# Row maxima taken by pairs of heads, with new step orders, in an attention and feed-forward block

### Which function is being tuned?

```python
xn = _layernorm(x)
# attention
q, k, v = jnp.split(xn @ Wqkv.T, 3, axis=-1)          # then 16 heads of 32
q = q * cos + rotate_half(q) * sin
k = k * cos + rotate_half(k) * sin
scores = jnp.einsum('bhqd,bhkd->bhqk', q, k) / math.sqrt(32) + causal_mask
attn = jax.nn.softmax(scores, axis=-1)
a = jnp.einsum('bhqk,bhkd->bhqd', attn, v) @ WO.T      # heads joined again
# feed-forward, 1408 wide
g = jnp.einsum('th,ih->ti', xn, gate_w) * gate_s
u = jnp.einsum('th,ih->ti', xn, up_w) * up_s
f = jnp.einsum('ti,hi->th', jax.nn.silu(g) * u, down_w) * down_s
y = x + a + f
```

### What was edited?

The maxima of a round are taken in two steps, one for heads 0 and 1 and one for heads 2 and 3, each followed by the shift of its own two heads; `exp` of a pair waits only for the shift of its pair. The first `p_hi` of a group has a further wait, on the `p_lo` steps of the group before. The order lists of all engines are new: in them `gate` and `up` of a chunk mostly stand side by side, the last `down` of a batch stands around the last `values` of that batch, in the list of the next, and the first `project_v` of a batch stands at the end of the list of the batch before. The diff, cut to the lists of TensorE and the heads of two others, and all of the code:

```diff
 BATCH_PE = """
-    scores:0.0.0 project_v:0.0 values:-1.3.1 values:-1.3.2 project_v:0.1 scores:0.0.1 project_v:0.2 out:-1.0
-    out:-1.1 project_qk:0.1.0 out:-1.2 scores:0.0.2 project_qk:0.1.1 project_v:0.3 gate:0.0 out:-1.3 values:0.0.0
-    scores:0.1.0 gate:0.1 values:0.0.1 up:0.0 gate:0.2 values:0.0.2 up:0.1 scores:0.1.1 up:0.2 gate:0.3
-    project_qk:0.2.0 up:0.3 project_qk:0.2.1 gate:0.4 scores:0.1.2 project_qk:0.3.0 up:0.4 gate:0.5 scores:0.2.0
-    up:0.5 project_qk:0.3.1 values:0.1.0 gate:0.6 turn_x:1.0 scores:0.2.1 gate:0.7 values:0.1.1 values:0.1.2 up:0.6
-    up:0.7 gate:0.8 up:0.8 scores:0.2.2 values:0.2.0 gate:0.9 up:0.9 scores:0.3.0 gate:0.10 values:0.2.1 up:0.10
-    turn_x:1.1 scores:0.3.1 down0:0.0 turn_x:1.2 values:0.2.2 down1:0.0 turn_x:1.3 down0:0.1 down1:0.1
-    project_qk:1.0.0 scores:0.3.2 down0:0.2 project_qk:1.0.1 values:0.3.0 down1:0.2 down0:0.3 down1:0.3
+    scores:0.0.0 down0:-1.3 values:-1.3.2 down1:-1.3 project_v:0.1 scores:0.0.1 project_v:0.2 project_v:0.3
+    project_qk:0.1.0 out:-1.0 project_qk:0.1.1 scores:0.0.2 out:-1.1 out:-1.2 out:-1.3 values:0.0.0 values:0.0.1
+    scores:0.1.0 gate:0.0 up:0.0 project_qk:0.2.0 values:0.0.2 scores:0.1.1 gate:0.1 project_qk:0.2.1 up:0.1
+    gate:0.2 up:0.2 project_qk:0.3.0 scores:0.1.2 values:0.1.0 gate:0.3 up:0.3 project_qk:0.3.1 scores:0.2.0
+    values:0.1.1 gate:0.4 up:0.4 gate:0.5 values:0.1.2 up:0.5 turn_x:1.0 scores:0.2.1 gate:0.6 up:0.6 gate:0.7
+    up:0.7 values:0.2.0 gate:0.8 scores:0.2.2 up:0.8 gate:0.9 up:0.9 gate:0.10 scores:0.3.0 up:0.10 values:0.2.1
+    turn_x:1.1 down0:0.0 scores:0.3.1 turn_x:1.2 values:0.2.2 down1:0.0 turn_x:1.3 down0:0.1 values:0.3.0
+    project_qk:1.0.0 scores:0.3.2 down1:0.1 project_qk:1.0.1 down0:0.2 project_v:1.0 values:0.3.1 down1:0.2
 """
...
 BATCH_DVE = """
-    down_scale:-1.3 max:0.0.0 norm:-1.3 v_lo:0.0 p_lo:0.0.0.0 max:0.0.1 v_lo:0.1 v_lo:0.2 p_lo:0.0.0.1 add_out:-1.0
-    add_out:-1.1 rope_cos:0.1.0 rope_swap:0.1.0 p_lo:0.0.1.0 p_lo:0.0.1.1 max:0.0.2 add_out:-1.2 rope_cos:0.1.1
-    rope_swap:0.1.1 p_lo:0.0.2.0 inverse:0.0 v_lo:0.3 p_lo:0.0.2.1 times_gate:0.0 add_out:-1.3 max:0.1.0
...
+    down_scale:-1.2 max:0.0.0.0 max:0.0.0.1 norm:-1.3 p_lo:0.0.0.0 v_lo:0.0 down_scale:-1.3 p_lo:0.0.0.1 v_lo:0.1
+    max:0.0.1.0 v_lo:0.2 max:0.0.1.1 v_lo:0.3 rope_cos:0.1.0 rope_swap:0.1.0 add_out:-1.0 p_lo:0.0.1.0 p_lo:0.0.1.1
+    rope_cos:0.1.1 rope_swap:0.1.1 max:0.0.2.0 max:0.0.2.1 add_out:-1.1 add_out:-1.2 inverse:0.0 p_lo:0.0.2.0
...
 BATCH_ACT = """
-    exp:0.0.0.0 exp:0.0.0.1 v_hi:0.0 a_hi:-1.3 p_hi:0.0.0.0 v_hi:0.1 p_hi:0.0.0.1 v_hi:0.2 exp:0.0.1.0 p_hi:0.0.1.0
-    exp:0.0.1.1 p_hi:0.0.1.1 qk_hi:0.1.0 exp:0.0.2.0 p_hi:0.0.2.0 exp:0.0.2.1 v_hi:0.3 p_hi:0.0.2.1 tanh:0.0
-    qk_hi:0.1.1 tanh:0.1 exp:0.1.0.0 p_hi:0.1.0.0 h_hi:0.0 exp:0.1.0.1 tanh:0.2 p_hi:0.1.0.1 h_hi:0.1 a_hi:0.0
...
+    exp:0.0.0.0 p_hi:0.0.0.0 v_hi:0.0 exp:0.0.0.1 a_hi:-1.3 p_hi:0.0.0.1 v_hi:0.1 v_hi:0.2 exp:0.0.1.0 v_hi:0.3
+    exp:0.0.1.1 p_hi:0.0.1.0 p_hi:0.0.1.1 qk_hi:0.1.0 exp:0.0.2.0 exp:0.0.2.1 p_hi:0.0.2.0 qk_hi:0.1.1 p_hi:0.0.2.1
+    tanh:0.0 exp:0.1.0.0 exp:0.1.0.1 p_hi:0.1.0.0 p_hi:0.1.0.1 h_hi:0.0 tanh:0.1 qk_hi:0.2.0 exp:0.1.1.0
...
@@ -719,14 +720,15 @@
                 nc.vector.scalar_tensor_tensor(v[:, LO, t, :], v_bank(t), QKV_OUT, v[:, HI, t, :], ALU.mult,
                                                ALU.subtract).then_inc(v_lo, 1)
 
-            def maxima(a, r):
-                n = 3 * a + r
-                dve.wait_ge(scored, n + 1)
+            def maxima(a, r, pair):
+                n = 6 * a + 2 * r + pair
+                heads = slice(2 * pair, 2 * pair + 2)
+                dve.wait_ge(scored, 3 * a + r + 1)
                 for i, at in ROUNDS[r]:
-                    last = nc.vector.tensor_reduce(top[:, SLOT[i], :], ps_s[:, :, at:at + (i + 1) * P], AX.X, ALU.max)
+                    last = nc.vector.tensor_reduce(top[:, SLOT[i], heads], ps_s[:, heads, at:at + (i + 1) * P], AX.X, ALU.max)
                 last.then_inc(max_done, 1)
                 dve.wait_ge(max_done, n + 1)
-                nc.vector.tensor_scalar(shift_p[:, SLOTS[r], :], top[:, SLOTS[r], :], -SCORE,
+                nc.vector.tensor_scalar(shift_p[:, SLOTS[r], heads], top[:, SLOTS[r], heads], -SCORE,
                                         float(np.log(P_SCALE)), ALU.mult, ALU.add).then_inc(shift_done, 1)
 
             def inverses(a):
@@ -854,7 +856,7 @@
 
             def exp(a, r, pair):
                 n = 3 * a + r
-                act.wait_ge(shift_done, n + 1)
+                act.wait_ge(shift_done, 2 * n + pair + 1)
 
                 if r == 0:
 
@@ -872,6 +874,9 @@
                 n = 3 * a + r
                 act.wait_ge(exp_done, 2 * n + pair + 1)
                 act.wait_ge(p_turned[HI], 16 * n)
+                if r == 0 and pair == 0:
+
+                    act.wait_ge(p_lo, 2 * n)
                 heads = slice(2 * pair, 2 * pair + 2)
                 nc.scalar.activation(p_half(HI, r)[:, heads, :], probs[:, heads, 0:WIDTH[r]], ACT.Copy).then_inc(p_hi, 1)
 
```

More of the change, by code:

```diff
@@ L87 @@
     turn_x:0.0 turn_x:0.1 turn_x:0.2 turn_x:0.3 project_qk:0.0.0 w_check:g0 project_qk:0.0.1 w_check:g1
[L88 to L95, removed]
-    project_qk:1.0.0 scores:0.3.2 down0:0.2 project_qk:1.0.1 values:0.3.0 down1:0.2 down0:0.3 down1:0.3
+    project_v:0.0 project_v:0.1 project_v:0.2 scores:0.0.0 project_v:0.3 w_check:g4 w_check:g3 w_check:g5 w_check:d5
@@ new lines @@
+    w_check:g2 project_qk:0.1.0 w_check:g6 scores:0.0.1 w_check:g7 w_check:g8 w_check:g9 project_qk:0.1.1
+    w_check:g10 scores:0.0.2 values:0.0.0 project_qk:0.2.0 w_check:d0 values:0.0.1 w_check:d1 project_qk:0.2.1
+    scores:0.1.0 w_check:d2 project_qk:0.3.0 w_check:d3 values:0.0.2 w_check:d4 turn_flag scores:0.1.1 known
+    gate:0.0 up:0.0 project_qk:0.3.1 gate:0.1 up:0.1 turn_x:1.0 scores:0.1.2 gate:0.2 up:0.2 gate:0.3 up:0.3
+    values:0.1.0 values:0.1.1 scores:0.2.0 gate:0.4 up:0.4 gate:0.5 up:0.5 values:0.1.2 gate:0.6 up:0.6 scores:0.2.1
@@ L97 @@
+    gate:0.7 up:0.7 gate:0.8 up:0.8 values:0.2.0 gate:0.9 scores:0.2.2 up:0.9 gate:0.10 scores:0.3.0 up:0.10
+    values:0.2.1 turn_x:1.1 down0:0.0 down1:0.0 down0:0.1 turn_x:1.2 scores:0.3.1 values:0.2.2 down1:0.1 turn_x:1.3
+    down0:0.2 project_qk:1.0.0 down1:0.2 scores:0.3.2 project_qk:1.0.1 project_v:1.0 values:0.3.0 values:0.3.1
 """
 BATCH_PE = """
-    scores:0.0.0 project_v:0.0 values:-1.3.1 values:-1.3.2 project_v:0.1 scores:0.0.1 project_v:0.2 out:-1.0
-    out:-1.1 project_qk:0.1.0 out:-1.2 scores:0.0.2 project_qk:0.1.1 project_v:0.3 gate:0.0 out:-1.3 values:0.0.0
@@ L114 @@
[L114 to L118, removed]
@@ L124 @@
-    down_scale:0.2
+    w_lo:p1 x_lo:0.3 w_lo:g0 scales rope_cos:0.0.0 rope_swap:0.0.0 w_lo:p2 w_lo:g1 rope_cos:0.0.1 rope_swap:0.0.1
+    w_lo:g2 w_lo:p3 v_lo:0.0 w_lo:g3 w_lo:d5 v_lo:0.1 w_lo:g4 max:0.0.0.0 w_lo:g5 max:0.0.0.1 v_lo:0.2 x_stats:1.0
+    w_lo:g6 p_lo:0.0.0.0 x_stats:1.1 w_lo:g7 p_lo:0.0.0.1 w_lo:g8 max:0.0.1.0 w_lo:g9 max:0.0.1.1 rope_cos:0.1.0
+    rope_swap:0.1.0 p_lo:0.0.1.0 w_lo:g10 v_lo:0.3 rope_cos:0.1.1 rope_swap:0.1.1 p_lo:0.0.1.1 w_lo:d0 max:0.0.2.0
+    max:0.0.2.1 w_lo:d1 rope_cos:0.2.0 rope_swap:0.2.0 p_lo:0.0.2.0 inverse:0.0 w_lo:d2 p_lo:0.0.2.1 rope_cos:0.2.1
@@ new lines @@
+    rope_swap:0.2.1 w_lo:d3 max:0.1.0.0 w_lo:d4 max:0.1.0.1 lo_diag w_lo:o0 flag rope_cos:0.3.0 rope_swap:0.3.0
+    max:0.1.1.0 p_lo:0.1.0.0 p_lo:0.1.0.1 times_gate:0.0 times_up:0.0 max:0.1.1.1 rope_cos:0.3.1 rope_swap:0.3.1
+    p_lo:0.1.1.0 w_lo:o1 times_gate:0.1 times_up:0.1 p_lo:0.1.1.1 x_stats:1.2 times_gate:0.2 max:0.1.2.0
+    times_up:0.2 max:0.1.2.1 norm:0.0 times_gate:0.3 times_up:0.3 inverse:0.1 p_lo:0.1.2.0 p_lo:0.1.2.1
+    times_gate:0.4 times_up:0.4 max:0.2.0.0 max:0.2.0.1 times_gate:0.5 times_up:0.5 norm:0.1 p_lo:0.2.0.0 row
@@ new lines @@
+    times_gate:0.6 times_up:0.6 max:0.2.1.0 p_lo:0.2.0.1 times_gate:0.7 times_up:0.7 max:0.2.1.1 times_gate:0.8
+    p_lo:0.2.1.0 times_up:0.8 p_lo:0.2.1.1 max:0.2.2.0 max:0.2.2.1 times_gate:0.9 times_up:0.9 inverse:0.2
+    times_gate:0.10 times_up:0.10 x_lo:1.0 p_lo:0.2.2.0 max:0.3.0.0 x_lo:1.1 p_lo:0.2.2.1 x_stats:1.3 max:0.3.0.1
+    down_scale:0.0 p_lo:0.3.0.0 p_lo:0.3.0.1 x_lo:1.2 max:0.3.1.0 down_scale:0.1 x_lo:1.3 max:0.3.1.1 x_stats:2.0
+    x_stats:2.1 p_lo:0.3.1.0 rope_cos:1.0.0 rope_swap:1.0.0 p_lo:0.3.1.1 max:0.3.2.0 rope_cos:1.0.1 rope_swap:1.0.1
@@ L125 @@
+    max:0.3.2.1 norm:0.2 p_lo:0.3.2.0 inverse:0.3 p_lo:0.3.2.1
 """
 BATCH_DVE = """
[L127 to L130 removed]
@@ new lines @@
+    rope_cos:0.1.1 rope_swap:0.1.1 max:0.0.2.0 max:0.0.2.1 add_out:-1.1 add_out:-1.2 inverse:0.0 p_lo:0.0.2.0
+    p_lo:0.0.2.1 add_out:-1.3 max:0.1.0.0 max:0.1.0.1 times_gate:0.0 times_up:0.0 rope_cos:0.2.0 rope_swap:0.2.0
+    p_lo:0.1.0.0 max:0.1.1.0 times_gate:0.1 p_lo:0.1.0.1 max:0.1.1.1 times_up:0.1 rope_cos:0.2.1 rope_swap:0.2.1
```

(38 more changed lines are left out.)

62 lines of the change are left out of this document (25 added, 37 removed).

### What does the profiler show before the change?

One profiled execution on the slowest core, in us unless ns is written; L12 is line 12 of the kernel. 1 busy time (PEld: TensorE's weight loads), 2 busy tenths in 40 slices (PEclk: granted clock), 3 DMA queues, 4 the chain that ended last, 5 costly groups with the idle time before them and its releaser, 6 DMA issues.

```text
span 1155.0 us, 24915 instructions
## 1 busy us (share of the span) xinstructions
PE 1031.7 (89%) x9797; PEld 491.4 (43%) x9797; DVE 877.6 (76%) x1137; ACT 673.8 (58%) x1612; POOL 548.5 (47%) x451
## 2 busy tenths in 40 slices
...
GB/s 362 176 82 94 89 141 91 112 81 112 138 119 97 79 123 140 104 102 83 138 91 123 89 106 133 96 110 97 98 150 117 93 94 102 119 107 104 87 129 87
DMA packets 384854, 132.73 MB, mean 115 GB/s; under 512 B 368864, under 2 KB 368864, under 8 KB 384736
## 3 DMA queue, kind: packets, MB, share of 16 engines
...
## 4 chain that ended last, share of the span: by engine, by line
PE 50%; DVE 17%; DMA 10%; issue 9%; POOL 7%; ACT 3%; SPq 2%; DVEq 0%; POOLq 0%; ACTq 0%
PE ps_f L588 10%; PE ps_a L475 8%; DMA pT<-p_lo_s 7%; PE ps_f L605 7%; PE ps_f L562 6%; DVE p_lo_s L749 6%; PE ps_f L574 5%; DVE top L726 4%; PE ps_v L492 3%; PE ps_s L508 3%; POOL hT L973 3%; PE ps_a L492 3%; SPq L426 2%; PE ps_s L513 2%; PE ps_v L530 2%
## 5 line engine op out<-in xcount | busy, mean ns | idle before, releaser
L866 ACT ACTIVATE probs<-ps_s,shift_p 128x384 f32<-128x384 f32 (+3 forms) x512 | 262.6, 525 | 159.5 <-DVE shift_p L729 135.4
L749 DVE TENSOR_TENSOR p_lo_s<-probs,p_hi_s 128x1024 f16<-128x1024 f32 (+1 forms) x192 | 246.2, 1291 | 45.7 <-DMA pT<-p_lo_s 38.9
L726 DVE TENSOR_REDUCE top<-ps_s 128x4 f32<-128x2048 f32 (+3 forms) x128 | 187.2, 1484 | 20.8 <-PE ps_s L513 20.2
L973 POOL TENSOR_TENSOR hT<-inner,hT 128x512 f16<-128x512 f32 x88 | 118.0, 1341 | 175.2 <-ACT hT L896 174.5
L944 POOL TENSOR_TENSOR x_sin<-x_sin,rope_s 128x512 f32<-128x512 f32 x64 | 105.3, 1646 | 199.3 <-DVE x_sin L715 199.3
L562 PE MATMUL ps_f<-xT,w_all 128*128 128x512 f16 x704 | 175.2, 394 | 23.5 <-DVE inner L760 20.1
L475 PE MATMUL ps_a<-xT,w_all 128*128 128x512 f16 x768 | 184.1, 391 | 5.2 <-DVE x_sin L715 3.8
L574 PE MATMUL ps_f<-xT,w_all 128*128 128x512 f16 x704 | 166.8, 380 | 17.7 <-DVE inner L766 17.6
L876 ACT ACTIVATE p_hi_s<-probs 128x1024 f16<-128x1024 f32 (+1 forms) x192 | 172.2, 916 | 8.8 <-DMA pT<-p_hi_s 7.2
L588 PE MATMUL ps_f<-w_all,hT 128*128 128x512 f16 x640 | 152.9, 392 | 1.1 <-POOL hT L973 1.1
L475 PEld LDWEIGHTS ps_a<-xT,w_all 128*128 128x128 f16 x768 | 76.0, 100 | 98.3 <-issue 10.8
...
## 6 DMA issues: line engine op xcount, KB each, us to landing
...
pT<-p_hi_s SPq DMA_TRANSPOSE x96, 4.3
pT<-p_lo_s SPq DMA_TRANSPOSE x96, 4.3
...
```

Source lines behind the costliest of these rows:

```text
L726: last = nc.vector.tensor_reduce(top[:, SLOT[i], :], ps_s[:, :, at:at + (i + 1) * P], AX.X, ALU.max)
L749: nc.vector.tensor_tensor(p_half(LO, r)[:, heads, :], probs[:, heads, 0:WIDTH[r]], p_half(HI, r)[:, heads, :], ALU.subtract).then_inc(p_lo, 1)
L866: last = nc.scalar.activation(probs[:, h, cols], ps_s[:, h, cols], ACT.Exp, bias=shift_p[:, SLOT[i], h:h + 1], scale=SCORE, accum_out=sums ...
L973: nc.gpsimd.tensor_tensor(hT[:, :, LO, c, :], inner[:, c % 2, :].rearrange("p (t q) -> p t q", t=TILES), hT[:, :, HI, c, :], ALU.subtract) ...
```

### How fast was the old version?

| before | value |
|---|---|
| median of 3 executions | 1155.55 us (1151.12 to 1157.05) |
| the profiled execution | 1156.77 us; its span 1155.0 us |
| TensorE busy | 1031.7 us, 89% |
| VectorE busy | 877.6 us, 76% |
| ScalarE busy | 673.8 us, 58% |
| GpSimd busy | 548.5 us, 47% |
| TensorE busy in the first 60 us | 36.45 us |
| TensorE busy from 320 to 1020 us | 648.35 us of 700 |
| TensorE busy in the last 35 us | 25.16 us |
| ScalarE idle ahead of the exp instructions | 159.5 us, of which 135.4 us until VectorE's shift |
| the chain of waits that ended last | PE 50%, DVE 17%, DMA 10%, issue 9%, POOL 7%, ACT 3% |

### Did it help?

About level: a run takes 0.43% less time than it did.

With the change the kernel takes 1150.68 us (median of 20 executions, 1148.58 to 1155.58), against 1156.43 us (median of 20, 1150.25 to 1161.93) before. The ratio is 0.9957, 95% interval 0.9942 to 0.9973: faster by 0.43%, or 5.7 us. The profiled execution has a span of 1148.8 us, against 1155.0 us.

What follows compares the result with a forecast made beforehand. The prediction took TensorE to bound the kernel, busy for 1031.7 of 1155.0 us. Its sum was 1155.5 - 12 - 2 + 6, about 1147 us, with a range of 1126 to 1167 us.

Steps and rivals of the forecast that it cites:

- the term of the orders: New step orders: about 12 us saved on TensorE's waits over seven batches and about 2 us at the end.
- that of the load: VectorE's added load of 40 us: 6 us lost, as steps that TensorE waits for stand behind longer queues.
- Only its idle time can move.: TensorE: its matmuls stay as they are, so only its 123 us of idle time can change.
- The load of the pairs, 40 us on VectorE.: VectorE: 128 more reduces, about 18 us, and 96 more shifts at 0.23 us, about 22 us.
- The early exp.: ScalarE: first exp of a 2048-element round starts about 1.1 us earlier, mostly off the path that sets the end.
- 12 us and 2 us for the orders: Savings: 12 us from waits for products and exp, 2 us from last down steps filling the gap before output projection.
- 6 us for the load: Loss set against the orders' savings: a seventh of VectorE's added 40 us.
- The 12 us: TensorE's waits: a quarter of 25.3 us for products, half of 7.2 us for exp; about 10 us in 700 us.
- the waits that the forecast named: TensorE from 320 to 1020 us: 25.3 us for VectorE's two feed-forward products and 7.2 us for exp.
- The way to the other side, half of VectorE's added load.: TensorE waits for VectorE: half of the added 40 us comes through, the order gains only 8 us, time 1168 us.
- the seventh that the sum took: Share of VectorE's added 40 us expected to reach the kernel's time, 6 us.

### Why the prediction came out, and which step of it failed

The number held: 1147 us was forecast, in a range of 1126 to 1167 us, and 1150.7 us was measured. The direction was right too. The chances put 0.53 on faster by more than 0.5% and 0.24 on within 0.5%, and the measured 0.43% is the second of these. The account behind the number did not hold, and the number came out by luck: the term of the orders was off by about 40 us and that of the load by 8 us, and the largest effect had no term in the sum.

**The main cause.** The gain of 5.7 us is what is left when two losses are set against the worth of one place in VectorE's list. The maxima by pairs in the old step orders, with the two halves side by side, took 1171.2 us (ratio 1.0129 to the kernel before). The new orders with whole maxima took 1183.5 us (1.0225). Both together, but with the two halves side by side, took 1198.5 us (1.0323). The kernel after differs from that one only in that other steps of VectorE stand between the halves in 7 of the 12 rounds of a batch, and it takes 1150.7 us (0.9957). Among these steps are the products of the feed-forward part and the low half of x, for which TensorE waits, and they come half of the maxima sooner. VectorE's busy time is 953.5 us in both kernels, and the first exp differs by 0.1 us; TensorE waited 60.0 us for the first product and the low half of x with the halves side by side, and 29.7 us with the steps between them. The same was seen in a kernel that gets its early exp without pairs (maxima of every second column, then a reduce of a constant table): moving that last reduce behind the urgent steps took the ratio from 1.0198 to 0.9833.

**"Only its idle time can move."** Wrong. TensorE's idle time rose from 123.3 to 127.0 us and its busy time fell from 1031.7 to 1021.8 us, at a mean granted clock of 0.969 instead of 0.963. The clearest place is the output projection at the end: behind gaps of 3.63 and 3.00 us it began at a granted clock of 0.50 and took 13.03 us, and with the last `down` in the gap it runs at 1.00 and takes 10.53 us. The busy time moves in slower kernels as well: with the pairs alone in the old orders it was 1025.8 us at 0.969, and with the halves side by side in the new orders 1037.8 us at 0.959.

**The load of the pairs, 40 us on VectorE.** VectorE's busy time grew by 75.9 us, but not by the pairs alone: they added 51.4 us in the old orders, and the new orders with whole maxima added 45.1 us for the same number of instructions. The reduces came as reckoned (18.4 us more by the forms, 18 us forecast). The shifts were forecast at 22 us and cost 45.1 us. The forecast priced them at the 0.23 us of the smaller form; the larger form took 0.45 us on average, and by the mean of both, 0.30 us, 96 more shifts are 29 us. The rest is that they got slower: 0.17 us each in the median, but 76 of 192 took over 0.3 us, against 22 of 96 before. The low halves of the probabilities took 21.0 us more (267.2 against 246.2 us) for the same instructions. (These figures by form add up to more than 75.9 us, since instructions of one engine overlap a little.)

**The early exp.** It starts 1.02 us earlier on average (3.82 to 2.80 us after the scores), where 1.1 us was forecast for the largest round. That most of this is off the path fits one run: with maxima of half the columns in the new orders exp came 0.68 us earlier than with whole maxima, and the time was 1181.0 against 1183.5 us, within the noise. But exp may not come later: made to wait for both pairs, and so for the steps between them too, the kernel took 1233.2 us.

**The sum, 12 us and 2 us for the orders against 6 us for the load.** This is the step that failed: it added the orders and the pairs as two terms, with a gain for the orders, and put the place between the halves at nothing. By themselves the orders cost 26 us where a gain of 14 us was forecast, and the pairs 14 us where a loss of 6 us was forecast. Together with the halves side by side they cost 37 us by the ratio, and the place between the halves, which has no term in the sum, gave 42 us by the ratios (48 us by the times). The 12 us are also added up too low: 10 us in a stretch of 700 us, which is 5.2 batches of 135.8 us, are over 13 us in seven batches.

Within the new kernel the waits that the forecast named did fall, and further than forecast: from 320 to 1020 us those for the products from 25.3 to 5.8 us and those for exp from 7.2 us to nothing. But `down` came to wait 17.5 us for the hidden layer (0.7 us before), and the transposed probabilities 8.5 us (3.2 us before), so that TensorE's idle time there fell by 4.3 us in all. The wait of `down` can't be had back by a swap: with the scores ahead of it, the wait was for exp (36.7 us in the whole span), and the kernel took 1161.1 us. In the five middle batches 6.4 us were gained, 2.9 us of idle and 3.5 us of busy time. The end gave 4.6 us where 2 us were forecast: 3.4 us less idle time, and 2.5 us less in the output projection by the clock, part of which the matmuls behind a new gap of 3.18 us gave back. The start lost 4.8 us, which was not in the sum: 10.0 us more idle time, less 5.2 us of busy time.

**The way to the other side, half of VectorE's added load.** It was nearer than the seventh that the sum took: with the pairs alone in the old orders 51.4 us of added busy time went with 14 us of added time, a little over a quarter.

**What stays open.** The lists of all engines differ in many places, and none of the runs takes them apart one by one. Two forms were not tried: the pairs with steps between them in the old orders, and whole maxima at another place in the new ones, so that the two losses above hold for the forms that ran. Why VectorE is busy for longer with the same instructions in the new orders was not taken apart beyond what the last section shows of the shifts. That the end gains by the moved `down` is read from the two timelines and was not tried alone, and neither was what the start loses.
